# Self-attention's opening reordered: transfers, low parts of x, and the first slots

## The edit

- The first Q piece of the weights is loaded first, then the first window of x in four chunks with a semaphore each; then the first K piece, the rotation's tables on a semaphore of their own, and the V pieces. The fifth piece (the second Q), the mask and the second window follow once the first piece's low part is there; the sixth (the second K), the V biases and the identity once the first K piece is ready.
- ScalarE rounds the first Q piece ahead of x; VectorE makes its low part, and those of x's first window. The first projection starts each chunk as that chunk is split. Sixteen matmuls on a constant tile run on TensorE ahead of it.
- The low parts of x's windows 1 to 3 move from VectorE to GpSimd, in slots 0, 1 and 2; the O pieces' low parts move from slot 0 to slot 1. b1's split moves from before the first rotation to the end of slot 0.
- In slots 1 and 2 the projection of q stands ahead of the scores of the unit before, and both rotations ahead of the products with the sign.
- The second load of x goes window by window instead of whole. Outside the stage a semaphore of the norm in the feed-forward block is merged with another.

```diff
     SCALED_IN = 4
+    WARM = 16
     Q0, K0, V0, V1, Q1, K1, O0, O1 = range(8)
...
         xT_in = [sem(f"xT_in{i}") for i in range(PAIRS)]
+        chunk_in = [xT_in[0]] + [sem(f"chunk_in{c}") for c in range(1, CH)]
+        rope_in = sem("rope_in")
+        first_low = sem("first_low")
         x_rounded = sem("x_rounded")
...
             windows = [(acc[:, 4 * w:4 * w + 4, :], xT[:, :, w * W:(w + 1) * W], xT_in[w]) for w in range(PAIRS)]
+            chunks = [(acc[:, c, :], xT[:, c, 0:W], chunk_in[c]) for c in range(CH)]
+            tables = [(dst[:], src, rope_in) for dst, src in (
+                (qk_bias, T["qk_bias"]), (cos, T["cos"]), (sin, T["sin"]))]
             consts = [(dst[:], src, const_in) for dst, src in (
-                (qk_bias, T["qk_bias"]), (cos, T["cos"]), (sin, T["sin"]), (tri, T["tri"]),
-                (ident, T["ident"]), (v_bias, T["v_bias"].partition_broadcast(P)))]
-
-            for dst, src, done in windows[:1] + stages[:2] + consts[:3] + stages[2:STG] + consts[3:] + windows[1:2]:
+                (tri, T["tri"]), (v_bias, T["v_bias"].partition_broadcast(P)), (ident, T["ident"]))]
+
+            for dst, src, done in stages[:1] + chunks + stages[1:2] + tables + stages[2:STG]:
                 sp.dma_start(dst, src).then_inc(done, 16)
+            sp.wait_ge(first_low, 1)
+            for dst, src, done in stages[Q1:Q1 + 1] + consts[:1] + windows[1:2]:
+                sp.dma_start(dst, src).then_inc(done, 16)
+            sp.wait_ge(w_ready, K0 + 1)
+            for dst, src, done in stages[K1:K1 + 1] + consts[1:]:
+                sp.dma_start(dst, src).then_inc(done, 16)
             sp.dma_start(b1[:, 0, :], T["b1"].rearrange("(p k) -> p k", p=P)).then_inc(b1_in, 16)
-            for n in range(STG, PIECES):
+            for n in (O0, O1):
                 sp.wait_ge(w_ready, n - STG + 1)
                 dst, src, done = stages[n]
                 sp.dma_start(dst, src).then_inc(done, 16)
             for dst, src, done in windows[2:]:
                 sp.dma_start(dst, src).then_inc(done, 16)
+            x_rows = T["x"].rearrange("b (j p) d -> p (b j) d", p=P)
+            sp.wait_ge(x_split, CH)
+            sp.dma_start(acc[:, 0:CH, :], x_rows[:, 0:CH, :]).then_inc(acc_in, 16)
             sp.wait_ge(b1_split, 5)
...
-            sp.wait_ge(x_split, TILES)
-            sp.dma_start(acc[:], T["x"].rearrange("b (j p) d -> p (b j) d", p=P)).then_inc(acc_in, 16)
+            for w in range(1, PAIRS):
+                sp.wait_ge(x_split, (w + 1) * CH)
+                sp.dma_start(acc[:, w * CH:(w + 1) * CH, :], x_rows[:, w * CH:(w + 1) * CH, :]).then_inc(acc_in, 16)
             def load_group(g, pieces):
...
         def tensor(pe):
-            def three(ps, pairs):
+            def three(ps, pairs, chunk_ready=None):
                 last = None
                 for n, (ah, al, bh, bl) in enumerate(pairs):
+                    if chunk_ready is not None:
+                        pe.wait_ge(chunk_ready, n + 1)
                     pe.matmul(ps, ah, bh, start=n == 0, stop=False)
...
                 piece = (QP, KP)[which][h]
-                if k < 2:
+                first = isinstance(t, int) and t == 0 and which == 0
+                if first:
+                    pe.wait_ge(first_low, 1)
+                elif k < 2:
                     wait(pe, w_ready, (t - h) + (piece + 1))
-                if which == 0 and h == 0:
+                if which == 0 and h == 0 and not first:
                     wait(pe, x_split, 4 * (w + 1))
                 wait(pe, qk_turned, (t - 1) * 2 + which + 1)
                 three((psQ, psK)[which][:, :],
                       [(w_hi[:, piece, c * P:(c + 1) * P], w_lo[:, piece, c * P:(c + 1) * P],
-                        x_hi[:, c, w * W:(w + 1) * W], x_lo[:, c, w * W:(w + 1) * W]) for c in range(CH)]
-                      ).then_inc(qk_proj, 1)
+                        x_hi[:, c, w * W:(w + 1) * W], x_lo[:, c, w * W:(w + 1) * W]) for c in range(CH)],
+                      x_split if first else None).then_inc(qk_proj, 1)
...
                 odd = k % 2 == 1
+                second = isinstance(t, int) and t in (1, 2)
+                if second:
+                    project(t, k, 0)
                 if live(t, 1):
...
                     turn(t - 2, 0)
-                if live(t, 0):
+                if live(t, 0) and not second:
                     project(t, k, 0)
...
+            pe.wait_ge(w_consts, 1)
+            for _ in range(WARM):
+                pe.matmul(psZ[:, 0:256], ones[:].bitcast(BF16)[:, 0:P], ones[:].bitcast(BF16), start=True, stop=True)
             slots(pe, emit)
         def vector(dve):
-            def split_x(w):
+            def split_first():
+                dve.wait_ge(w_rounded, 1)
+                nc.vector.tensor_tensor(w_lo[:, Q0, :], stage[:, Q0, :], w_hi[:, Q0, :].bitcast(F32), ALU.subtract
+                                        ).then_inc(first_low, 1)
                 for c in range(CH):
-                    dve.wait_ge(x_rounded, w * CH + c + 1)
-                    tok = slice(w * W, (w + 1) * W)
-                    nc.vector.tensor_tensor(x_lo[:, c, tok], acc[:, w * CH + c, :], x_hi[:, c, tok].bitcast(F32),
-                                            ALU.subtract).then_inc(x_split, 1)
+                    dve.wait_ge(x_rounded, c + 1)
+                    nc.vector.tensor_tensor(x_lo[:, c, 0:W], acc[:, c, :], x_hi[:, c, 0:W].bitcast(F32), ALU.subtract
+                                            ).then_inc(x_split, 1)
...
             nc.vector.memset(nrnd[:], -ROUND).then_inc(w_consts, 1)
-            split_x(0)
-            split_bias()
-            dve.wait_ge(const_in, 96)
+            split_first()
+            dve.wait_ge(rope_in, 48)
...
                     scale_weights()
+                opening = isinstance(t, int) and t in (1, 2)
+                if opening:
+                    rope(t, k, 0, bass.ds(group(t, k, i) * 2 + k % 2, 1))
                 if live(t, 1):
...
                     add_output(t - 1, (k - 1) % 8, 1)
-                if live(t, 0):
+                if opening:
+                    rope(t, k, 1, bass.ds(group(t, k, i) * 2 + k % 2, 1))
+                elif live(t, 0):
                     rope(t, k, 0, bass.ds(group(t, k, i) * 2 + k % 2, 1))
                 if odd and o_live(t, k):
                     add_output(t, k, 0)
                 if live(t, 1):
                     times_sign(t - 1, 0)
                     times_sign(t - 1, 1)
-                if live(t, 0):
+                if live(t, 0) and not opening:
                     rope(t, k, 1, bass.ds(group(t, k, i) * 2 + k % 2, 1))
...
                     add_output(t, k, 0)
-                if isinstance(t, int) and t < PAIRS - 1:
-                    split_x(t + 1)
+                if isinstance(t, int) and t == 0:
+                    split_bias()
                 if isinstance(t, int) and i == SCALED_IN and k == 6:
...
             def round_x(w):
-                act.wait_ge(xT_in[w], 16)
+                if w > 0:
+                    act.wait_ge(xT_in[w], 16)
                 for c in range(CH):
+                    if w == 0:
+                        act.wait_ge(chunk_in[c], 16)
                     nc.scalar.copy(x_hi[:, c, w * W:(w + 1) * W], acc[:, w * CH + c, :]).then_inc(x_rounded, 1)
...
+            round_piece(0, Q0)
             round_x(0)
-            for n in range(STG):
+            for n in (K0, V0, V1, Q1, K1):
                 round_piece(0, n)
             round_x(1)
-            for n in range(STG, PIECES):
+            for n in (O0, O1):
                 round_piece(0, n)
...
         def gpsimd(pool):
-            def split_low(n, g_done):
+            def split_low(n, g_done, count=1):
                 pool.wait_ge(w_rounded, g_done + (n + 1))
                 nc.gpsimd.tensor_tensor(w_lo[:, n, :], stage[:, n % STG, :], w_hi[:, n, :].bitcast(F32),
-                                        ALU.subtract).then_inc(w_ready, 1)
+                                        ALU.subtract).then_inc(w_ready, count)
+
+            def split_x(w):
+                tok = slice(w * W, (w + 1) * W)
+                for c in range(CH):
+                    pool.wait_ge(x_rounded, w * CH + c + 1)
+                    nc.gpsimd.tensor_tensor(x_lo[:, c, tok], acc[:, w * CH + c, :], x_hi[:, c, tok].bitcast(F32),
+                                            ALU.subtract).then_inc(x_split, 1)
...
                     add_rope(t, k, 0)
+                    add_rope(t, k, 1)
                     split_low(K1, 0)
-                    add_rope(t, k, 1)
-                    split_low(O0, 0)
-                    split_low(O1, 0)
+                    split_x(1)
                 elif live(t, 0):
                     add_rope(t, k, 0)
                     add_rope(t, k, 1)
                 if live(t, 1):
                     norm(t - 1, 0)
                     norm(t - 1, 1)
-
```

(24 more changed lines are left out.)

## The computation

```python
q = jnp.einsum('bpd,hde->bphe', resid_pre, W_Q) + b_Q
k = jnp.einsum('bpd,hde->bphe', resid_pre, W_K) + b_K
v = jnp.einsum('bpd,hde->bphe', resid_pre, W_V) + b_V
cos, sin = _rope_cos_sin(S, D_HEAD, q.dtype)
q = _apply_rotary(q, cos, sin)
k = _apply_rotary(k, cos, sin)
scores = jnp.einsum('bqhd,bkhd->bhqk', q, k) / ATTN_SCALE
scores = jnp.where(causal[None, None], scores, 0)
max_v = jnp.max(jnp.abs(scores), axis=-1, keepdims=True)
sgn = jnp.sign(scores)
attn_w = sgn * jnp.exp(sgn * scores - max_v)
attn = attn_w / (jnp.sum(jnp.abs(attn_w), axis=-1, keepdims=True) + 1e-06)
z = jnp.einsum('bkhd,bhqk->bqhd', v, attn)
out = jnp.einsum('bqhd,hdm->bqm', z, W_O) + b_O
x = _layernorm(x + out, axis=-1)
```

## The kernel as it stood

| | before |
|---|---|
| median of 3 runs | 1523.41 us |
| profiled execution, its own time | 1524.37 us |
| its span in the profile | 1522.5 us |
| PE busy | 1388.2 us (91%) |
| DVE busy | 1231.4 us (81%) |
| ACT busy | 801.8 us (53%) |
| POOL busy | 741.3 us (49%) |
| chain that ended last | PE 45%, DVE 32%, issue 11%, POOL 7%, ACT 3% |

### One profiled run, no edit

How to read it: one execution, slowest core, us unless ns; L and a number is a source line. 1 busy time by engine, 2 the same in 40 slices (tenths; PEclk the granted TensorE clock), 3 DMA queues, 4 the chain that set the end, 5 groups by cost and what they waited for, 6 DMA issues and landing times.

```text
span 1522.5 us, 24965 instructions
## 1 busy us (share of the span) xinstructions
PE 1388.2 (91%) x8338; PEld 1090.1 (72%) x8338; DVE 1231.4 (81%) x1990; ACT 801.8 (53%) x1798; POOL 741.3 (49%) x781
## 2 busy tenths in 40 slices
PE   5899999999999999999999999889999997459986
PEld 4788888888888888888888888767777775213332
DVE  6988888888888888888887888647788888669996
ACT  4444444545445444455555455445655555248884
POOL 4434335235334334333443433354677775547984
PEclk9999999999999999999999999989999999679998
DMA  5401101011011010021112011230000004014433
GB/s 209 164 3 42 56 15 42 28 42 42 28 42 41 29 42 15 15 70 56 36 45 101 14 62 35 76 112 15 15 15 14 14 1 173 0 26 96 88 86 94
DMA packets 73380, 79.92 MB, mean 52 GB/s; under 512 B 46006, under 2 KB 46518, under 8 KB 72892
## 3 DMA queue, kind: packets, MB, share of 16 engines
q1 hardware_dynamic: 73276, 78.73, 17.0%
HBM read 59.83 MB, written 8.40 MB: 45 GB/s over the span
## 4 chain that ended last, share of the span: by engine, by line
PE 45%; DVE 32%; issue 11%; POOL 7%; ACT 3%; DMA 1%; DVEq 1%; SPq 0%; POOLq 0%; ACTq 0%
PE psum L326 9%; PE psum L328 8%; PE psum L327 8%; DVE rope_b L513 6%; PE psum L942 3%; PE psum L367 3%; DVE p L522 3%; DVE total_e L526 3%; DVE acc L556 2%; PE psum L943 2%; PE psum L944 2%; DVE s L494 2%; PE psum L388 2%; DVE rope_a L513 2%; DVE xinv L1095 2%
## 5 line engine op out<-in xcount | busy, mean ns | idle before, releaser
L730 POOL TENSOR_TENSOR qk<-rope_a,rope_b 128x512 f32<-128x512 f32 x128 | 177.2, 1384 | 569.2 <-DVE rope_b L513 569.2
L326 PE MATMUL psum<-x_hi,w_hi 128*128 128x512 f32 x512 | 210.3, 411 | 11.2 <-POOL w_lo L724 11.2
L328 PE MATMUL psum<-x_hi,w_lo 128*128 128x512 f32 x512 | 201.6, 394 | 0.0
L327 PE MATMUL psum<-x_lo,w_hi 128*128 128x512 f32 x512 | 200.7, 392 | 0.0
L513 DVE SCALAR_TENSOR_TENSOR rope_b<-psum,qk_bias,sin 64x512 f32<-64x512 f32 x256 | 192.0, 750 | 3.7
L604 ACT ACTIVATE e<-s 128x384 f32<-128x384 f32 x128 | 66.3, 518 | 243.1 <-DVE s L494 243.1
L494 DVE SCALAR_TENSOR_TENSOR s<-psum,tri 128x384 f32<-128x384 f32 x128 | 70.7, 552 | 121.5 <-PE psum L367 121.5
L326 PE MATMUL psum<-w_hi,x_hi 128*128 128x256 f32 x512 | 147.4, 288 | 0.0
L327 PE MATMUL psum<-w_lo,x_hi 128*128 128x256 f32 x512 | 144.7, 283 | 0.0
L328 PE MATMUL psum<-w_hi,x_lo 128*128 128x256 f32 x512 | 144.6, 282 | 0.0
L618 ACT ACTIVATE e<-p 128x128 f32<-128x128 f32 x128 | 39.3, 307 | 184.5 <-DVE p L522 184.5
(11 more groups left out here) (184 smaller groups left out, 3883.7 us busy)
## 6 DMA issues: line engine op xcount, KB each, us to landing
stage<-w_self_dram SPq DMA_DIRECT2D x64, 256.0 KB, 2.9
w_raw<-w_ffn_dram SPq DMA_DIRECT2D x32, 512.0 KB, 3.7
acc<-xT_dram SPq DMA_DIRECT2D x4, 1024.0 KB, 7.7
acc<-x_dram SPq DMA_DIRECT2D x1, 4096.0 KB, 15.0
w_signs<-w_sign SPq DMA_DIRECT2D x16, 256.0 KB, 2.2
c_raw<-ctxT_dram SPq DMA_DIRECT2D x8, 512.0 KB, 3.6
xstage<-w_cross_dram SPq DMA_DIRECT2D x16, 256.0 KB, 3.0
w<-w_signs SPq DMA_DIRECT2D x2, 2048.0 KB, 11.8
```

The costliest lines, as they stand in the source:

```text
L326: pe.matmul(ps, ah, bh, start=n == 0, stop=False)
L327: pe.matmul(ps, ah, bl, start=False, stop=False)
L328: last = pe.matmul(ps, al, bh, start=False, stop=n == len(pairs) - 1)
L730: nc.gpsimd.tensor_tensor(qk[:, k % 2, which, :], rope_a[:, which, :], rope_b[:, which, :], ALU.add).then_inc(qk_ready, 1)
```

## Timing with the edit

The kernel needs nearly the same time, 0.24% less.

The changed kernel takes 1522.0 us (median of 19 runs, 1516.87 to 1525.22); the kernel before, run beside it, 1525.0 us (19 runs, 1523.33 to 1526.86). The ratio is 0.9976, with a 95% interval of 0.9968 to 0.9983: faster by about 3 us, where 13 were forecast. The profiled execution took 1523.98 us, its span is 1521.8 us.

The account below looks back on a forecast made before the run. The opening was taken as the bound, through TensorE's waits and a full VectorE: about 7 us plus 13.7 us saved, about 21, less about 8 for GpSimd's queue, net 13; 1523.4 - 13 = 1510.4 us, between 1504 and 1517.

Parts of the forecast that it names:

- The opening forward by 7 us: First projection at the start: earlier begin and shorter matmuls bring the opening forward by about 7 us.
- the two parts of the forecast: First projection: begins at about 6 us instead of 11.24; its twelve matmuls fall from 5.28 us to near 2.94.
- 13.7 us of splitting leave VectorE: Ends of slots 0, 1 and 2: 6.46, 3.60 and 3.61 us of splitting x leave VectorE, 13.7 us saved.
- About 8 us lost to GpSimd's queue: Slots 1 and 2: moved splits and O pieces queue ahead of the sums releasing the scores; about 8 us lost.
- Later slots carry the gain to the end: Slots after the opening: in order on every engine, they carry the net gain of 13 us to the end.
- The way to the other side: Opening: GpSimd becomes the limit, splits stretched to twice 15.6 us; 31 us added against 21 saved, 1533 us; slower 0.03.

Follow-up runs that it names:

- both losses mended: Changed kernel with GpSimd's split of x's second window behind its first sum of slot 1 and slot 2 in the old order; 1514.99 us, ratio 0.9937.

## Review

### Why the prediction was right in direction and wrong in size

The work goes by units, one head of one window of x each, and by slots, one per unit, through which all engines go together; slot 1 ends where the scores of unit 1 start. Leads are given at these starts, from one profile of each kernel.

**The main cause.** The change was worth 3.0 us (1525.0 to 1522.0) where 13 were forecast, above all because b1's split (VectorE's five short operations that cut the bias b1 into parts), moved to the end of slot 0, ran beside the split of x (the subtractions that make its low parts) that had been moved to GpSimd. VectorE's four operations on 16 columns behind the first took 1.2 us each instead of 0.17, the rotation of the second q began at 23.80 us instead of 19.20, and TensorE waited 5.45 us and then ran at a granted clock of 0.81 over the slot. With GpSimd's split of that window put behind the first sum of slot 1, and nothing else, the four took 0.17 to 0.18 us, the granted clock of the slot was 1.00, the scores of unit 3 started 6.5 us earlier (58.14 against 64.59), and the kernel took 1517.1 us. The second cause is the new order in slot 2, told below.

**The opening forward by 7 us.** It came, by another route. The sums that release the scores of unit 0 were done at 17.62 us instead of 24.73, 7.1 us earlier, in the timelines of POOL of the kernel before and of the changed one:

```profile
23.02 1.71 POOL L730 TENSOR_TENSOR qk<-rope_a,rope_b 128x512 f32<-128x512 f32 x1
```

```profile
16.32 1.30 POOL L776 TENSOR_TENSOR qk<-rope_a,rope_b 128x512 f32<-128x512 f32 x1 [1.05 <-DVE rope_b L543]
```

The scores themselves started only 5.4 us earlier, since in the new order a projection of q stands ahead of them, 2.75 us of work that came behind them before. Of the two parts of the forecast, the first held: the first projection started at 5.63 us, not 11.24. The second did not: it took 5.0 us and not near 2.9. The clock does not explain that. Its last matmuls were spaced by 0.43 us from 8.06 us on, in spite of the sixteen matmuls on constants; but in the kernel with b1's split put at the end of slot 3 they kept the faster spacing of 0.23 us, and from the first projection's start to that of the next passed 5.0 us all the same, in waits for the chunks and for the low part of the first K piece.

**13.7 us of splitting leave VectorE.** The step that failed. The splits did leave, but slot 1, which was to lose the longest one (6.46 us), grew from 14.61 us to 18.15. The prediction gave b1's split no term at all after its move. And it took 6.46, 3.60 and 3.61 us as what the splits cost, where the same four subtractions took 2.50 almost alone: all three ran beside GpSimd, the longest beside operations on 512 columns, the others beside four on 128, as this line of POOL in the kernel before shows for the split from 39.48 to 43.08 us. The overlap with GpSimd was not removed by the change, only passed on to b1's split.

```profile
39.30 3.24 POOL L737 TENSOR_TENSOR p<-p,inv 128x128 f32<-128x128 f32 x4
```

**About 8 us lost to GpSimd's queue.** No such loss showed. In the changed kernel TensorE's scores waited only 1.2 us in all for GpSimd's sums in the first 70 us, and ahead of the sums for k in slots 1 to 3 GpSimd was idle 3.86, 4.77 and 2.69 us. With the other two losses taken away TensorE's waits for the sums were 3.9 us, of which GpSimd's queue explains about 1.4.

**The new order in slots 1 and 2.** It was not priced. In slot 2 it takes the projection of q out from between the two transposes; the second then waits 2.75 us for ScalarE's copy of the first, and VectorE 4.0 us for the projection of k behind it. With slot 2 alone put back in the old order the scores of unit 3 started 4.8 us earlier, some 0.9 of it already there at unit 0, ahead of the edit, and the kernel took 1518.8 us. With GpSimd's split of x moved behind the first sum as well, it took 1515.0 us.

**Later slots carry the gain to the end.** True of the attention: 4.87 us of lead at unit 3 and 4.63 at unit 63, and 13.3 and 13.7 with both losses mended. That this is the 13 of the forecast is in part luck: the 13.7 us for the splits and the 8 us for the queue were both too large, and they cancel. With both losses mended slots 2 and 3 took 13.61 and 12.74 us, of which TensorE was busy for 12.10 and 11.93, so a slot of 15.0 us had no more than about 3 us to give. Behind the attention the forecast was not true: the remaining stretch, the same instructions but for one merged semaphore, lasted 556.4 us in the profile of the kernel before and 557 to 561 us in those of the changed kernel and its variants. At the start of the feed-forward block four groups of matmuls ran at the slow pace (1.9 us for four matmuls instead of 1.04), where the kernel before had two. In medians 4.6 us of lead became 3.0, and 13.7 became 10.5. Whether this is chance, or follows from the shifted start or from the merged semaphore, is open.

**The way to the other side**, splits on GpSimd stretched to twice their time and all ahead of the sums, did not come: four splits of x took 5.0 us, where four of the weights had taken 5.19 in the kernel before.

### What to carry to other kernels

When work moves to another engine, ask what will run beside it at its new time: here four operations of 0.17 us became seven times as long, 4.85 us together, and that cost 6.5 us three slots on. The same operation with several durations in one timeline (2.50, 3.60 and 6.46 us for the same four splits) is the sign to look for. And an operation that stands between two steps through one buffer is filling a wait; before it is moved ahead, see what will stand in that gap.

### What the runs showed of the hardware that was not expected

VectorE's short operations on SBUF were held by GpSimd's: 1.20 to 1.22 us each beside subtractions that took 1.26 (5.03 for four), 0.17 to 0.18 without them. Rotations that read PSUM took 0.75 us in both cases. GpSimd was not slowed by these short operations (5.03 us beside b1's split, 5.02 in the run without), but it was by longer ones: the low parts of the two O pieces took 3.42 us beside VectorE's split of x in the kernel before, and 2.50 without it in the changed kernel, as the two timelines of POOL show:

```profile
24.68 3.42 POOL L724 TENSOR_TENSOR w_lo<-stage,w_hi 128x512 fp32r<-128x512 f32 x2
```

```profile
40.83 2.50 POOL L763 TENSOR_TENSOR w_lo<-stage,w_hi 128x512 fp32r<-128x512 f32 x2
```

The Trainium skill, GPSIMD Engine Reference, section Specifications, says that GpSimd's SBUF interfaces are shared with VectorE, with contention for VectorE instructions in a 2-port mode or with two SBUF inputs. The trace agrees for the two subtractions, which have two SBUF inputs (1.21 and 1.22 us); that the casts, with one input, were held as long (1.20 and 1.22) would need the first case, which no run here tells apart.

The changed kernel's 19 runs spread over 8.4 us, those of the kernel before over 3.5. What makes a run of one kernel longer or shorter was not profiled. Between the profiles of the different kernels the stretch behind the attention varies by 4.8 us, and in one place that was read, groups of matmuls ran at about half the pace after a wait; what decides how long they do was not found.
